# Two pairs of chains in place of four single ones: 512 columns a pass, and a new order

## The chip, the core and the metric

The kernel runs on one core of a Trainium2 chip. The metric is the device time of one execution in microseconds. TensorE multiplies matrices and transposes, VectorE (DVE) and ScalarE (ACT) read its results and work on them element by element, GpSimd (POOL) does small arithmetic between tiles, and SyncE issues most transfers. Each engine works through its own instructions in order, and semaphores tie the engines to each other.

## What is computed

Sixteen sequences of 256 tokens with 128 features pass through one block. A modulation (shift, scale and gate rows per sequence, from a small product with `silu(c)`) surrounds two parts.

```
h = layernorm(x) * (1 + ca) + sa
x = x + ga * attn(h)          # 4 encoder layers, then a layernorm
h = layernorm(x) * (1 + cb) + sb
x = x + gb * ffn(h)           # 8 experts, top 2 of 8, and a shared one

encoder layer:
  h = layernorm(x); q, k, v = h @ Wq + bq, h @ Wk + bk, h @ Wv + bv
  qp, kp = elu(q) + 1, elu(k) + 1           # 16 heads of 8
  x = x + (qp (kp' v) / (qp sum(kp))) @ Wo + bo
  x = x + relu(layernorm(x) @ W1 + b1) @ W2 + b2
ffn:
  coef = the two largest of softmax(h @ router), the others 0
  out = sum over experts of coef_e * (silu(h @ gate_e) * (h @ up_e)) @ down_e, and the shared expert
```

## The kernel before

One sequence is a *chain*. Four chains, A to D, are in flight at once, and a loop of four steps (`for i in range(STEPS)`) takes the sixteen sequences. Every chain has its own tiles and two of the eight PSUM banks. A token tile is 128 tokens by 128 features, two per chain.

Work of one layer for a chain, in the names that the prediction uses: `transposes(n)` (n even before attention, odd before the feed-forward part) turns the tokens; ScalarE's `transposed` copies them as `x_hi`, rounded to FP32R, and VectorE's `low_part` writes the rest as `x_lo`. A product with weights is then three FP32R passes (high by high, low weight by high, high weight by low). `project_keys` makes keys and values, `project_queries` the queries over 256 columns; `key_exps`, `query_exps` (ScalarE), `positive_keys`, `positive_queries` (VectorE) make them positive; `sums` and `masked` make the heads' sums, `attend` uses them, `divided` divides (three VectorE instructions). `out_project` transposes the result, ScalarE copies it (`att_transposed`), `out_project2` multiplies by Wo. `move` adds to the stream x on VectorE, `squares` (ScalarE) and `rstd` (GpSimd) give the norm's factor, and for even n `scale` (VectorE) applies it. `expand` makes the 512 hidden columns in two halves of two 256-column products, `relu` (ScalarE) evicts them, `contract` multiplies back, as plain fp32, which the trace shows as two passes each.

After four layers come the experts: `logits`, `logits2`, VectorE's `route` and `weights` (many small instructions), `gate` and `up` of three groups (the group 2 is the shared expert), `silu`, `gate_up`, then `coef_transposes`, `coefs`, `spread` (coefficients across features by a selecting product), `weigh`, `down` and `finish`.

The order is written out by hand, engine by engine: five lists of calls (SyncE, ScalarE, GpSimd, VectorE, TensorE), one per engine, the same in each step. An engine that waits in its list holds all that is behind it. The chains stand about a quarter of a layer apart. Queries and expand of one chain, for instance, on TensorE:

```
def project_queries(b, i, l):
    exact(b, b.ps[:, 0, 0:T], wqkv_hi[:, l, 0:D], wqkv_lo[:, l, 0:D]).then_inc(b.s_qkvps.sem, 1)
```

All matmuls have the line of the helper `mm` (L1612), so the tiles tell them apart in the profile: `ps` and a letter is the bank of a chain, `H` the hidden tile, `w_hi`, `w_lo` the expanding weights, `wgu` those of gate and up, `eqk` exponentials.

Of the kernel before, what the change touches and what calls it, by code (L numbers as in the profile page):

```python
# [8 lines left out]
F32 = mybir.dt.float32  # L9
# [8 lines left out]
P = 128  # L18
CHAINS = 4
TILES = T // P  # L20
# [12 lines left out]
EXPERT_PS = ("logits", "gate2", "up2", "gate0", "up0", "coefT", "spread0", "gate1", "up1", "spread1", "down")  # L33
EXPERT_ACT = ("exp", "silu2", "silu0", "coefT", "silu1")
EXPERT_UNITS = ("product2", "product0", "weighed0", "product1", "weighed1")
BEFORE = {0: "product2", 1: "product0"}
MOD_STEPS = 8
ROUTE_STEPS = 14
# [63 lines left out]
def program(nc, x_in, Wq, bq, Wk, bk, Wv, bv, Wo, bo, W1, b1, W2, b2, ln1_s, ln1_b, ln2_s, ln2_b, lnf_s, lnf_b,  # L102
# [3 lines left out]
    with ctx:  # L106
# [17 lines left out]
        par = sb("par", [6 * LAYERS, D])  # L124
        parT = sb("parT", [P, 6 * LAYERS])
        c_in = sb("c_in", [BATCH, D])
# [10 lines left out]
        H = sb("H", [P, CHAINS * CH * T])  # L137

# [29 lines left out]

        class Chain:
            pass  # L170

        chains = []
        for c in range(CHAINS):
            b = Chain()
            b.c = c
            n = "ABCD"[c]
            b.xe = [sb(f"x{n}{k}", [P, TILES, XW]) for k in range(2)]
# [11 lines left out]
            b.gu = sb("gu" + n, [P, 2, T])  # L189
            b.z = b.gu[:, 0, :].rearrange("p (t f) -> p t f", f=D)  # L190
            b.attT = b.gu[:, 1, :]
            b.zie = sb("zi" + n, [P, TILES, D + 1])
            b.zi = b.zie[:, :, 0:D]
            b.x_hi = sb("xhi" + n, [P, T], F32R)
            b.x_lo = sb("xlo" + n, [P, T], F32R)
            b.eqk = sb("eqk" + n, [P, 2, T])
            b.eq, b.ek = b.eqk[:, 0, :], b.eqk[:, 1, :].rearrange("p (t f) -> p t f", f=D)
            b.qp = sb("qp" + n, [P, T])
# [7 lines left out]
            b.h = H[:, c * CH * T:(c + 1) * CH * T].rearrange("p (c t) -> p c t", t=T)  # L206

            b.hs = b.qp
# [13 lines left out]
            b.coefT = sb("coefT" + n, [S_ALL, T], F32R)  # L222
            b.ps = ctx.enter_context(nc.psum_tensor("ps" + n, [P, 2, 512], F32))

            def sig(name, per, n=n):
                return Signal(sem(name + n), per)

            b.s_inrstd = sig("inrstd", 2)
            b.s_inshift = sig("inshift", 1)
            b.s_in = sig("in", 3)  # L230
            b.s_centred = sig("centred", 2)
            b.s_moved = sig("moved", LAST + 1)
            b.s_squares = sig("squares", LAST)
            b.s_rstd = sig("rstd", LAST + 2)
            b.s_normed = sig("normed", LAYERS + 1)


            b.s_biased = sig("biased", 2 * LAYERS + 1)
            b.s_tps = sig("tps", 2 * LAYERS + 1)
            b.s_xT = sig("xT", 2 * LAYERS + 1)  # L240
            b.s_x_lo = sig("xlo", 2 * LAYERS + 1)
            b.s_qkvps = sig("qkvps", 2 * LAYERS)
            b.s_exp = sig("exp", 2 * LAYERS)
            b.s_pos = sig("pos", 2 * LAYERS)
            b.s_linps = sig("linps", 2 * LAYERS)
            b.s_kv = sig("kv", LAYERS)
            b.s_att = sig("att", 4 * LAYERS)
            b.s_outps = sig("outps", 2 * LAYERS)
            b.s_attT = sig("attT", LAYERS)
            b.s_w1ps = sig("w1ps", PAIRS * LAYERS)  # L250
            b.s_h = sig("h", PAIRS * LAYERS)
            b.s_w2ps = sig("w2ps", LAYERS)
            b.s_mod = sig("mod", 2)
            b.s_route = sig("route", ROUTE_STEPS)
            b.s_eps = sig("eps", len(EXPERT_PS))
            b.s_eact = sig("eact", len(EXPERT_ACT))
            b.s_units = sig("units", len(EXPERT_UNITS))
            b.s_out = sig("out", 1)
            chains.append(b)
        AB, CD = chains[:2], chains[2:]  # L260
        A, B = AB
        C, D_ = CD
# [28 lines left out]
        s_ehigh, s_elow = sem("ehigh"), sem("elow")  # L291
# [88 lines left out]
        def _(act):  # L380
# [78 lines left out]
            def squares(b, i, n):  # L459

                if n == 1:
                    act.wait_ge(b.s_centred.sem, b.s_centred.value(i, 2))
                else:
                    act.wait_ge(b.s_moved.sem, b.s_moved.value(i, n - 1))
                unused = b.zie if n == 1 else flat(b.eqk[:, :, :])[:, 0:TILES * (D + 1)].rearrange(
                    "p (t f) -> p t f", f=D + 1)
                for t in range(TILES):
                    last = act.activation(unused[:, t, :], b.xe[i % 2][:, t, 0:1 + D], ACT.Square, scale=float(D) ** -0.5,  # L468
                                          accum_out=b.ms[:, t:t + 1])
                last.then_inc(b.s_squares.sem, 1)  # L470

            def key_exps(b, i, l):

                act.wait_ge(b.s_qkvps.sem, b.s_qkvps.value(i, 2 * l + 1))
# [4 lines left out]
            def query_exps(b, i, l):  # L479
                act.wait_ge(b.s_qkvps.sem, b.s_qkvps.value(i, 2 * l + 2))  # L480
                act.activation(b.eq, b.ps[:, 0, 0:T], ACT.Exp, bias=-1.0).then_inc(b.s_exp.sem, 1)
# [5 lines left out]
            def relu(b, i, l, k):  # L487
                act.wait_ge(b.s_w1ps.sem, b.s_w1ps.value(i, l * PAIRS + k + 1))
                if i == 0 and l == 0 and b is C:
                    act.wait_ge(s_ones, 1)  # L490
                act.activation(b.h[:, 2 * k:2 * k + 2, :], b.ps[:, k, :].rearrange("p (c t) -> p c t", t=T),  # L491
                               ACT.Relu).then_inc(b.s_h.sem, 1)

            def experts_high():
# [3 lines left out]
                               wgu[:, :, :, :].rearrange("p k c n -> p (k c n)"), ACT.Copy).then_inc(s_ehigh, 1)  # L498
# [9 lines left out]
            def router_exp(b, i):  # L508
                act.wait_ge(b.s_route.sem, b.s_route.value(i, 3))
                act.activation(b.ex[:, :, :], b.ls[:, :, :], ACT.Exp).then_inc(b.s_eact.sem, 1)  # L510

            def coefs(b, i):
                act.wait_ge(b.s_eps.sem, b.s_eps.of(EXPERT_PS, "coefT", i))
                act.activation(b.coefT[:, :], b.ps[:, 0, 0:T], ACT.Copy)\
                    .then_inc(b.s_eact.sem, 1)

            def silu(b, i, k):
                act.wait_ge(b.s_eps.sem, b.s_eps.of(EXPERT_PS, "up2" if k == 2 else f"gate{k}", i))
                if k in BEFORE:
                    act.wait_ge(b.s_units.sem, b.s_units.of(EXPERT_UNITS, BEFORE[k], i))  # L520
                width, bank = (2 * T, 1 - k) if k < PAIRS else (T, 0)
                act.activation(b.eqk[:, :, :].rearrange("p a t -> p (a t)")[:, 0:width], b.ps[:, bank, 0:width],
                               ACT.Silu).then_inc(b.s_eact.sem, 1)
# [6 lines left out]
            centre(B, 0)  # L530
            bias_rows(1)
            transposed(A, 0, 0)
            squares(B, 0, 1)
            key_exps(A, 0, 0)
            query_exps(A, 0, 0)
            transposed(B, 0, 0)
            less_wo_means(0)
            high(1)
            key_exps(B, 0, 0)
            query_exps(B, 0, 0)  # L540
            bias_high(1)
# [1626 lines left out]
```

## Time and profile before

| | |
|---|---|
| median of 3 runs | 582.92 us (582.63 to 583.69) |
| the profiled execution, first to last instruction | 581.6 us |
| TensorE busy | 558.9 us (96%), 4572 matmul records |
| weight loads | 532.6 us (92%) |
| VectorE, ScalarE, GpSimd busy | 437.6 us (75%), 398.4 us (69%), 261.8 us (45%) |
| chain that ended last | TensorE 87%, VectorE 4%, ScalarE 4%, GpSimd 3% |

Busy time is the union of an engine's instructions; a matmul's record runs from its start to the arrival of its result, while the next has already started, so start to start is the measure of a stream. Records of ScalarE and VectorE overlap in the same manner.

### The profile page before, as it was taken

The numbers are of one execution on the slowest core, as the hardware profiler recorded it, in microseconds if no ns is written. First come the engines' busy times: TensorE is split into PE (matmuls) and PEld (weight loads), VectorE is DVE, ScalarE is ACT, GpSimd is POOL, SyncE is SP. The second block draws the span as 40 slices with busy tenths as digits, with TensorE's granted clock in tenths as the row PEclk, the third lists the DMA queues.
The fourth block names the chain that finished last, engine by engine and source line by source line (L and its number), as shares of the span: only waits on it lengthen the run. The fifth ranks groups of instructions, "written<-read, shape, count | busy, mean of one in ns | idle before, by whom it ended". The sixth has DMA issues, their size and how long they took to land.

```text
span 581.6 us, 13216 instructions
## 1 busy us (share of the span) xinstructions
PE 558.9 (96%) x4572; PEld 532.6 (92%) x4572; DVE 437.6 (75%) x1543; ACT 398.4 (69%) x1395; POOL 261.8 (45%) x431
## 2 busy tenths in 40 slices
PE   6899999999999999999999999998999999999997
PEld 3588998998999999998999999998999999999896
DVE  5868677777986777777996777768897676667795
ACT  2888698886766766686585666687676666666651
POOL 4353566654323446654503446556404244355420
PEclk9999999999999999999999999999999999999999
DMA  7700523100000000000000000000000000000000
GB/s 228 214 5 0 201 50 115 68 1 2 20 2 19 1 2 2 1 2 2 2 20 20 1 2 1 1 2 2 2 19 20 2 2 1 2 2 1 2 19 18
DMA packets 11049, 15.60 MB, mean 27 GB/s; under 512 B 960, under 2 KB 8224, under 8 KB 10600
## 3 DMA queue, kind: packets, MB, share of 16 engines
q1 hardware_dynamic: 8904, 12.54, 6.9%
q0 software_dynamic: 448, 1.25, 0.8%
q10 hardware_dynamic: 1632, 0.98, 0.6%
q8 instruction: 36, 0.59, 0.4%
q14 instruction: 29, 0.24, 0.1%
HBM read 12.63 MB, written 2.14 MB: 25 GB/s over the span
## 4 chain that ended last, share of the span: by engine, by line
PE 87%; DVE 4%; ACT 4%; POOL 3%; issue 1%; ACTq 1%; DVEq 0%; POOLq 0%
PE psA L1612 21%; PE psB L1612 20%; PE psC L1612 20%; PE psD L1612 18%; PE psC L1684 1%; PE psB L1684 1%; PE psA L1684 1%; PE psD L1684 1%; PE psC L1735 1%; PE psD L1735 1%; PE psB L1735 1%; PE psA L1735 0%; ACT H L491 0%; POOL xA L839 0%; POOL rstdC L841 0%
## 5 line engine op out<-in xcount | busy, mean ns | idle before, releaser
L841 POOL TENSOR_TENSOR rstdA<-msA,neghalf 128x2 f32<-128x2 f32 x20 | 14.3, 716 | 68.6 <-ACT eqkA L468 65.4
L841 POOL TENSOR_TENSOR rstdD<-msD,neghalf 128x2 f32<-128x2 f32 x20 | 14.0, 698 | 58.6 <-ACT ziD L468 52.7
L1612 PE MATMUL psA<-w,H 128*128 128x128 f32 x256 | 33.1, 275 | 0.0
L1612 PE MATMUL psC<-w,H 128*128 128x128 f32 x256 | 33.1, 275 | 0.0
L1612 PE MATMUL psD<-w,H 128*128 128x128 f32 x256 | 32.4, 275 | 0.0
L1612 PE MATMUL psB<-w,H 128*128 128x128 f32 x256 | 31.8, 275 | 0.0
L1612 PEld LDWEIGHTS psA<-w,H 128*128 128x128 f32 x256 | 31.0, 192 | 0.0
L1612 PEld LDWEIGHTS psC<-w,H 128*128 128x128 f32 x256 | 30.9, 192 | 0.0
L1612 PEld LDWEIGHTS psD<-w,H 128*128 128x128 f32 x256 | 30.6, 192 | 0.0
L1612 PEld LDWEIGHTS psB<-w,H 128*128 128x128 f32 x256 | 30.3, 192 | 0.0
L468 ACT ACTIVATE eqkA<-xA 128x129 f32<-128x129 f32 x64 | 19.4, 308 | 15.6 <-DVE xA L1196 9.9
L841 POOL TENSOR_TENSOR rstdC<-msC,neghalf 128x2 f32<-128x2 f32 x20 | 14.0, 700 | 28.6 <-ACT eqkC L468 25.6
L491 ACT ACTIVATE H<-psB 128x512 f32<-128x512 f32 x32 | 18.1, 594 | 8.9 <-PE psB L1612 8.9
L491 ACT ACTIVATE H<-psD 128x512 f32<-128x512 f32 x32 | 18.0, 586 | 7.8 <-PE psD L1612 7.8
L485 ACT ACTIVATE guA<-psA 128x256 f32<-128x256 f32 x16 | 6.1, 383 | 24.3 <-PE psA L1735 24.3
L468 ACT ACTIVATE eqkC<-xC 128x129 f32<-128x129 f32 x64 | 19.5, 307 | 4.0 <-DVE xC L1191 2.0
L841 POOL TENSOR_TENSOR rstdB<-msB,neghalf 128x2 f32<-128x2 f32 x20 | 13.9, 693 | 15.7 <-ACT eqkB L468 13.1
L468 ACT ACTIVATE eqkB<-xB 128x129 f32<-128x129 f32 x64 | 19.4, 309 | 1.8 <-DVE xB L1191 0.9
L858 POOL TENSOR_TENSOR xD<-xD,b_all 128x256 f32<-128x256 f32 x16 | 10.9, 682 | 21.0 <-PE psD L1684 21.0
L468 ACT ACTIVATE eqkD<-xD 128x129 f32<-128x129 f32 x64 | 19.3, 310 | 0.2
L1612 PE MATMUL psB<-xhiB,w_hi 128*128 128x256 f32 x64 | 19.3, 323 | 0.0
L491 ACT ACTIVATE H<-psA 128x512 f32<-128x512 f32 x32 | 18.8, 619 | 0.7
(588 smaller groups left out, 2384.7 us busy)
## 6 DMA issues: line engine op xcount, KB each, us to landing
M<-modulation_rows SPq DMA_DIRECT2D x2, 1280.0 KB, 8.2
M<-modulation_rows SPq DMA_DIRECT2D x1, 2560.0 KB, 8.7
out<-X SPq DMA_DIRECT2D x16, 128.0 KB, 1.9
M<-in_attn_W SPq DMA_DIRECT2D x3, 256.0 KB, 4.0
X<-in_attn_x_in ACTq DMA_DIRECT2D x2, 256.0 KB, 3.5
M<-in_attn_W ACTq DMA_DIRECT2D x1, 256.0 KB, 3.6
wo<-in_attn_Wo POOLq DMA_DIRECT2D x1, 256.0 KB, 4.7
wm<-in_wmod SPq DMA_DIRECT2D x1, 256.0 KB, 4.2
```

Of the source, the lines that this page charges most:

```text
L468: last = act.activation(unused[:, t, :], b.xe[i % 2][:, t, 0:1 + D], ACT.Square, scale=float(D) ** -0.5, accum_out=b.ms[:, t:t + 1])
L485: act.activation(b.attT, b.ps[:, 1, 0:T], ACT.Copy).then_inc(b.s_attT.sem, 1)
L491: act.activation(b.h[:, 2 * k:2 * k + 2, :], b.ps[:, k, :].rearrange("p (c t) -> p c t", t=T), ACT.Relu).then_inc(b.s_h.sem, 1)
L841: pool.tensor_tensor(b.rstd[:, :], b.ms[:, :], neghalf[:, :], ALU.pow).then_inc(b.s_rstd.sem, 1)
L858: pool.tensor_tensor(x(b, i), x(b, i), w[:, l:l + 1, :].to_broadcast([P, TILES, D]), ALU.add)\
L1612: return pe.matmul(o, lhsT, rhs, start=start, stop=stop)
L1684: last = pe.transpose(b.ps[:, n % 2, t * P:(t + 1) * P], src[:, t, :], ident)
L1735: last = pe.transpose(b.ps[:, 1, t * P:(t + 1) * P], b.att[:, t, :], ident)
```

## The change

Chains A and B become the pair AB, C and D the pair CD. A pair has four banks, and its `x_hi`, `x_lo`, exponentials, queries, products and hidden tiles lie side by side, chain by chain. Queries, expand, gate, up and spread are issued once for both chains, 512 columns a pass, each into a bank of its own. What evicts them (`query_exps`, `positive_queries`, `relu`, `silu`, `gate_up`, `weigh`, `coefs`) takes 512 columns too, and waits on semaphores of the pair. Transposes, keys, sums, attend, the two output products, contract, logits and down remain per chain. The sets of semaphores change with it, two small input tiles move into H, the discarded output of `squares` goes elsewhere, and all the lists are written anew: the chains of a pair run next to each other, the pairs about half a layer apart.

The core of the diff (the lists are shown from layer 0 to layer 2 for TensorE, without the folding of weights in the first step):

```diff
-            def exact(b, o, w_hi, w_lo):
-                mm(o, w_hi, b.x_hi[:, :], stop=False)
-                mm(o, w_lo, b.x_hi[:, :], start=False, stop=False)
-                return mm(o, w_hi, b.x_lo[:, :], start=False)
+            def wide(w, outs, low, sem):
+                x_hi, x_lo = flat(w.x_hi[:, :, :]), flat(w.x_lo[:, :, :])
+                for o, w_hi, w_lo in outs:
+                    mm(o, w_hi, x_hi, stop=False)
+                    mm(o, w_lo, x_hi, start=False, stop=False)
+                if low is not None:
+                    for b in w.chains:
+                        pe.wait_ge(b.s_x_lo.sem, low(b))
+                for o, w_hi, w_lo in outs:
+                    mm(o, w_hi, x_lo, start=False).then_inc(sem, 1)
...
-            def project_queries(b, i, l):
-                exact(b, b.ps[:, 0, 0:T], wqkv_hi[:, l, 0:D], wqkv_lo[:, l, 0:D]).then_inc(b.s_qkvps.sem, 1)
+            def project_queries(w, i, l):
+                wide(w, [(bank(w, 0, 0), wqkv_hi[:, l, 0:D], wqkv_lo[:, l, 0:D])], None, w.s_wide.sem)
...
+            def expand(w, i, l, k):
+                if k == 0:
+                    for b in w.chains:
+                        pe.wait_ge(b.s_xT.sem, b.s_xT.value(i, 2 * l + 2))
...
+                wide(w, [(bank(w, k, j), w1_hi[:, l, c * P:(c + 1) * P], w1_lo[:, l, c * P:(c + 1) * P])
+                         for j, c in enumerate((2 * k, 2 * k + 1))],
+                     (lambda b: b.s_x_lo.value(i, 2 * l + 2)) if k == 0 else None, w.s_wide.sem)
...
-            def relu(b, i, l, k):
+            def relu(w, i, l, c):
+                act.wait_ge(w.s_wide.sem, w.s_wide.value(i, l * (1 + CH) + c + 2))
...
+                act.activation(w.h[:, c, :], bank(w, c // 2, c % 2), ACT.Relu).then_inc(w.s_qexp_h.sem, 1)
...
             def contract(b, i, l, k):
-                pe.wait_ge(b.s_h.sem, b.s_h.value(i, l * PAIRS + k + 1))
+                pe.wait_ge(b.pair.s_qexp_h.sem, b.pair.s_qexp_h.value(i, l * (1 + CH) + 2 * k + 3))
...
+            def coef_transposes(w, i):
+                pe.wait_ge(w.s_units.sem, w.s_units.of(EXPERT_UNITS, "product00", i))
+                for b in w.chains:
+                    pe.wait_ge(b.s_route.sem, b.s_route.value(i, b.s_route.per))
```

TensorE's list after the change, in reading order:

```
layer 0: keys(D,0) transposes(A,1) queries(CD,0) transposes(B,1) sums(C,0) sums(D,0)
  expand(AB,0,0) expand(AB,0,1) attend(C,0) attend(D,0) contract(B,0,0) contract(B,0,1)
  contract(A,0,0) contract(A,0,1) out_project(C,0) out_project(D,0) out_project2(C,0)
  transposes(B,2) out_project2(D,0) transposes(A,2) keys(B,1) transposes(C,1) keys(A,1)
  queries(AB,1) transposes(D,1) sums(B,1) sums(A,1) expand(CD,0,0) expand(CD,0,1) attend(A,1)
  contract(C,0,0) contract(C,0,1) out_project(A,1) attend(B,1) contract(D,0,0) contract(D,0,1)
  out_project(B,1) out_project2(A,1) transposes(C,2) out_project2(B,1)
layer 1: keys(C,1) transposes(D,2) transposes(A,3) transposes(B,3) keys(D,1) queries(CD,1)
  expand(AB,1,0) expand(AB,1,1) sums(D,1) contract(B,1,0) attend(D,1) sums(C,1) contract(B,1,1)
  contract(A,1,0) contract(A,1,1) out_project(D,1) attend(C,1) out_project2(D,1) out_project(C,1)
  transposes(B,4) transposes(A,4) out_project2(C,1) keys(B,2) keys(A,2) queries(AB,2) sums(B,2)
  sums(A,2) transposes(D,3) transposes(C,3) attend(B,2) attend(A,2) expand(CD,1,0) out_project(B,2)
  expand(CD,1,1) out_project2(B,2) out_project(A,2) contract(C,1,0) out_project2(A,2) ...
layer 2: ... contract(A,2,1) sums(D,2) attend(C,2) transposes(B,6) attend(D,2) out_project(C,2) keys(B,3) ...
layer 3: ... out_project(D,3) out_project(C,3) contract(A,3,0) out_project2(D,3) out_project2(C,3)
  contract(A,3,1) transposes(D,7) transposes(C,7) expand(CD,3,0) expand(CD,3,1) logits(B)
  contract(D,3,0) logits(A) contract(D,3,1) logits2(B) logits2(A) contract(C,3,0) contract(C,3,1)
experts: gate(AB,2) up(AB,2) gate(AB,0) up(AB,0) coef_transposes(AB) spread(AB,0) gate(AB,1) up(AB,1)
  logits(C) logits(D) spread(AB,1) down(A,0) logits2(C) logits2(D) gate(CD,2) up(CD,2) gate(CD,0)
  down(A,1) up(CD,0) down(B,0) coef_transposes(CD) down(B,1) spread(CD,0) gate(CD,1) ...
```

## Rows read from the trace of the kernel before

**Rows 1.** The page: busy times, granted clock by slices, chain by engine.
```profile
PE 558.9 (96%) x4572; PEld 532.6 (92%) x4572; DVE 437.6 (75%) x1543; ACT 398.4 (69%) x1395; POOL 261.8 (45%) x431
...
PEclk9999999999999999999999999999999999999999
...
PE 87%; DVE 4%; ACT 4%; POOL 3%; issue 1%; ACTq 1%; DVEq 0%; POOLq 0%
```

**Rows 2.** Windows of 20 us: busy us and (instructions) of each engine.
```profile
120.00:140.00 20.00, 18.51 (x154) 17.53 (x153) 15.20 (x63) 15.20 (x54) 9.58 (x16) 1.00 0.01 2
...
200.00:220.00 20.00, 20.00 (x172) 19.73 (x171) 15.57 (x54) 13.89 (x53) 10.26 (x16) 1.00 0.01 1
```

**Rows 3.** Time line of TensorE in layer 1: start us, us, what, passes.
```profile
201.98 0.28 PE L1612 MATMUL psA<-xhiA,w_hi 128*128 128x256 f32 x1
202.10 0.27 PE L1612 MATMUL psA<-xhiA,w_lo 128*128 128x256 f32 x1
...
205.13 0.65 PE L1612 MATMUL psC<-kvC,qpC 128*128 128x144 f32 x4
205.62 1.05 PE L1612 MATMUL psA<-w,H 128*128 128x128 f32 x8
...
208.78 0.38 PE L1735 MATMUL psC<-K,attC 128*128 128x128 f32 x2
```

**Rows 4.** The router's matmuls (tile wr) of A, in two steps.
```profile
L1612 PE MATMUL psA<-wr,kpA x4: 256/256/277, 133.6 to 134.0; 128*128 128x8 f32 x4
...
L1612 PE MATMUL psA<-wr,kpA x4: 256/256/277, 269.6 to 270.0; 128*128 128x8 f32 x4
```

**Rows 5.** FP32R passes of 384 and 512 columns (folding of weights): min/median/max ns.
```profile
L1612 PE MATMUL psA<-wgu_lo,unit x2: 440/440/441, 27.5 to 57.3; 2*128 2x384 f32 x2
...
L1612 PE MATMUL psB<-wgu_lo,unit x2: 493/496/500, 30.3 to 62.5; 2*128 2x512 f32 x2
```

**Rows 6.** Matmuls by form, one operand of A each: count | busy us, mean ns.
```profile
L1612 PE MATMUL psA<-xhiA,w_hi 128*128 128x256 f32 x64 | 17.3, 293 | 0.0
...
L1612 PE MATMUL psA<-xhiA,wgu_hi 128*128 128x256 f32 x40 | 11.6, 307 | 0.0
...
L1612 PE MATMUL psA<-xhiA,wqkv_hi 128*128 128x256 f32 x16 | 4.5, 280 | 0.0
...
L1612 PE MATMUL psA<-coefTA,sel_hi 128*128 128x256 f32 x16 | 3.2, 281 | 0.0
```

**Rows 7.** Time line of VectorE: moves, scale, division, low part.
```profile
199.94 0.61 DVE L1196 SCALAR_TENSOR_TENSOR xD<-psD,rstdD,xD 128x128 f32<-128x128 f32 x2 [0.60 <-PE psD L1612]
...
200.91 0.41 DVE L1191 TENSOR_TENSOR xB<-psB,xB 128x256 f32<-128x256 f32 x1
...
202.10 0.42 DVE L1131 TENSOR_TENSOR xnD<-xD,rstdD 128x254 f32<-128x254 f32 x1
...
206.34 0.18 DVE L1174 TENSOR_SCALAR denC<-psC 128x32 f32<-128x32 f32 x1
...
206.95 0.43 DVE L1178 TENSOR_TENSOR attC<-psC,rdenC 128x256 f32<-128x256 f32 x1
207.35 0.42 DVE L1147 TENSOR_TENSOR xloB<-psB,xhiB 128x256 fp32r<-128x256 f32 x1
```

**Rows 8.** Time line of ScalarE: first and last instruction of squares, a transposed copy.
```profile
202.37 0.32 ACT L468 ACTIVATE eqkB<-xB 128x129 f32<-128x129 f32 x1
...
202.87 0.20 ACT L468 ACTIVATION_READ_ACCUMULATOR eqkB<-xB 128x1 f32 x1
...
206.93 0.39 ACT L445 ACTIVATE xhiB<-psB 128x256 fp32r<-128x256 f32 x1 [1.02 <-PE psB L1684]
```

**Rows 9.** Time line of GpSimd: one rstd.
```profile
210.52 0.70 POOL L841 TENSOR_TENSOR rstdA<-msA,neghalf 128x2 f32<-128x2 f32 x1 [6.03 <-ACT eqkA L468]
```

**Rows 10.** Time line of VectorE: first and last instruction of the experts' weights.
```profile
141.45 0.17 DVE L1276 TENSOR_REDUCE sumA<-exA 128x2 f32<-128x16 f32 x1
...
142.54 0.17 DVE L1285 TENSOR_TENSOR columnsB<-coefB,columnsB 128x16 fp32r<-128x16 f32 x1
```

More of the change, by code:

```diff
@@ L1789, in logits2 @@
                     last = mm(b.ps[:, 1, t * EXPERTS:(t + 1) * EXPERTS], b.xT[:, t * P:(t + 1) * P], wr[:, :])
-                last.then_inc(b.s_eps.sem, 1)
-            def two(b, w, k, bank, first, low=None):
-                high_then_low(b, [(b.ps[:, bank, first + j * T:first + (j + 1) * T], wgu_hi[:, w, c, :], wgu_lo[:, w, c, :])
-                                  for j, c in enumerate(range(2 * k, min(2 * k + 2, CH + 1)))], low)\
-                    .then_inc(b.s_eps.sem, 1)
-            def gate(b, i, k):
+                last.then_inc(b.s_logits_down.sem, 1)
@@ L1798, in gate, with units @@
+            def units(w, n, k, banks, low=None):
+                wide(w, [(bank(w, *o), wgu_hi[:, n, c, :], wgu_lo[:, n, c, :]) for o, c in zip(banks, range(2 * k, CH + 1))],
+                     low, w.s_eps.sem)
+            def gate(w, i, k):
                 if k == 2:
-                    two(b, 0, k, 0, 0, b.s_x_lo.value(i, 2 * LAYERS + 1))
+                    units(w, 0, k, ((0, 0),), lambda b: b.s_x_lo.value(i, 2 * LAYERS + 1))
                 elif k == 0:
-                    pe.wait_ge(b.s_route.sem, b.s_route.value(i, 1))
@@ L1946, in _ @@
-                sums(D_, i, 1)
-                expand(B, i, 1, 0)
+                out_project2(D_, i, 1)
                 out_project(C, i, 1)
-                attend(D_, i, 1)
-                expand(B, i, 1, 1)
+                transposes(B, i, 4)
+                transposes(A, i, 4)
                 out_project2(C, i, 1)
-                contract(B, i, 1, 0)
-                out_project(D_, i, 1)
-                contract(B, i, 1, 1)
-                transposes(A, i, 4)
-                out_project2(D_, i, 1)
@@ L1968, in _ @@
+                sums(B, i, 2)
+                sums(A, i, 2)
+                transposes(D_, i, 3)
+                transposes(C, i, 3)
+                attend(B, i, 2)
+                attend(A, i, 2)
+                expand(CD, i, 1, 0)
+                out_project(B, i, 2)
+                expand(CD, i, 1, 1)
+                out_project2(B, i, 2)
+                out_project(A, i, 2)
                 contract(C, i, 1, 0)
-                sums(B, i, 2)
+                out_project2(A, i, 2)
@@ L2011, in _ @@
+                transposes(C, i, 5)
+                sums(B, i, 3)
+                transposes(D_, i, 5)
                 sums(A, i, 3)
-                project_keys(B, i, 3)
-                project_queries(B, i, 3)
+                expand(CD, i, 2, 0)
+                expand(CD, i, 2, 1)
+                attend(B, i, 3)
                 contract(C, i, 2, 0)
+                contract(C, i, 2, 1)
+                out_project(B, i, 3)
                 attend(A, i, 3)
-                transposes(D_, i, 5)
@@ L2050, in _ @@
                 out_project(D_, i, 3)
+                out_project(C, i, 3)
+                contract(A, i, 3, 0)
                 out_project2(D_, i, 3)
+                out_project2(C, i, 3)
+                contract(A, i, 3, 1)
+                transposes(D_, i, 7)
                 transposes(C, i, 7)
+                expand(CD, i, 3, 0)
+                expand(CD, i, 3, 1)
+                logits(B, i)
+                contract(D_, i, 3, 0)
                 logits(A, i)
-                expand(C, i, 3, 0)
```

1383 lines of the change are left out of this document (649 added, 734 removed).

## The prediction

> **What bounds the kernel now.** I read the page first: TensorE is busy for 96% of the span, the granted clock stays at full speed (2.4 GHz) in every slice, and 87% of the chain that ended last is TensorE [rows 1]. So its stream of passes, and the holes in it, are the time. Busy time hides holes, because a pass overlaps the next; I therefore count passes. The windows by 20 us show 172 passes in a stretch inside the layers and 154 in the one where the router of A and B begins [rows 2]. The time line of TensorE gives start to start: a 256-column FP32R pass follows the last after 0.12 us (202.10 less 201.98; over longer runs 0.1175), eight fp32 passes of `contract` take 1.05 us with a tail of 0.28, so 0.110 each, and four passes of `attend` 0.49 us, 0.122 each [rows 3].
>
> One step of the loop is 136.0 us: the router's first matmul of A stands at 133.6 in one step and at 269.6 in the next [rows 4]. It issues 1128 passes (4572 in all less some 60 of the start, over four steps): 472 FP32R, 64 of `attend`, 592 other fp32. That is 472 x 0.1175 + 64 x 0.122 + 592 x 0.110 = 128.4 us, so 7.6 us per step are holes. About 3 lie around the experts (the 18 missing passes of 120 to 140 are 2.1 of them), and 4.6 in the four layers, 1.15 a layer. Four chains, each with its own place in the order, nearly always leave something that is ready.
>
> **The wide passes.** Per chain and step, 94 passes of 256 columns become halves of wide ones: 12 of queries, 48 of expand, 30 of gate and up, 4 of spread (the rows count four steps of one operand each: 16, 64, 40, 16, and the hi, lo and low forms repeat them) [rows 6]. So 188 wide passes replace 376 per step, 752 in all. None is in the trace in that state. Two halves cost 235 ns today: that is the dear end, no gain. The cheap end is 512 columns at one per cycle of 2.4 GHz, 213 ns. The nearest rows are the folding passes: 384 columns last 440 ns, 512 last 496, so 0.44 ns a column [rows 5], and 117.5 + 256 x 0.44 = 230. I take 222, between that and the cheap end: 13 ns each (0 to 22), 2.4 us per step, 9.8 us in all. TensorE's work is then 126.0 us per step.
>
> The Trainium skill, "TensorE: Matmul & The Clock Gate", Back-to-back issue gap, gives N/2.4 + 2.5 ns for an isolated stream. By that rule a 256-column pass would take 109 and a wide one 216 ns, and pairing would save 2.5 ns a pass, 1.9 us in all. The trace does not agree on the first: it has 117.5 for 256 columns.
>
> **The other engines.** A merged query eviction on ScalarE and VectorE, one merged coefficient copy and one silu and one product fewer per pair save a fixed part of each instruction. The order of exponentials and silus also changes tables less often. Neither engine is the chain's [rows 1]: TensorE's stream hides them, so I cost this at nothing. Where that cover is gone, a merged eviction makes the first chain wait for the second's half; the holes below contain it. Loads, stores and DMA queues keep their work; the start only reorders it (within 2 us either way, I take 0).
>
> **The waits that lockstep adds.** Now a wide query pass needs both chains of the pair, and so does every expand. What a chain does between passes is unchanged, and its latencies are in the rows: transposed copy 0.39; low part 0.42; dividing 206.34 to 207.38, 1.04; move 0.42 (0.61 after contract); two squares 202.37 to 203.06, 0.70; rstd 0.70; scale 0.42 [rows 7 to 9]. A pass's result arrives some 0.17 us after the next could issue, and each hand-over takes about 0.04. So from TensorE's side:
> - attend to out_project: 0.17 + 1.04 + 0.08 = 1.29 us
> - out_project2 to the next odd transposes (move, squares, rstd): 0.17 + 0.42 + 0.70 + 0.70 + 0.18 = 2.17
> - last contract to the even transposes (with the longer move and scale): 2.82
> - transposes to the pass that reads them: 0.63
>
> Against these I set TensorE time that the new order puts between (transposes 0.22, keys 0.71, wide queries 0.67, sums 0.44, attend 0.49, out_project 0.22, out_project2 0.44, half an expand 1.33, half a contract 0.88). Before, 3.6 us stand between attend and out_project of C (205.13 to 208.78) [rows 3]. In the new order:
> - layer 1, out_project(C) behind attend(C): only out_project2(D), 0.44. Hole 0.85.
> - layer 2, out_project(C): transposes(B) and attend(D), 0.71. Hole 0.58.
> - layer 0, transposes(A, 2) behind contract(A): two out_projects, out_project2(C), transposes(B), out_project2(D), 1.54, and out_project2(C) itself waits 0.41 for its transposed copy, which only out_project(D) covers. Holes 0.41 and 0.87.
> - after layer 3, transposes(D, 7) has 1.33 of cover for 2.17, transposes(C, 7) comes 0.45 after it because C's squares and rstd queue behind D's, and expand(CD) follows at once: 0.84 + 0.45 + 0.63 = 1.9 us in one place.
> - experts of A and B: coef_transposes(AB) directly follows up(AB, 0) and waits for the product and for the weights, some 1.1 us of small instructions that already fill VectorE [rows 10]: about 0.9; the coefficient copy behind it, with nothing between it and spread, another 0.8; up(AB, 1) behind the weighing 0.6, and smaller ones 1.0.
>
> Going through layers 0 to 2 this way, with holes of 0.1 to 0.4 at keys, sums and out_project2 beside the large ones, I come to 1.3 to 3.0 us a layer; I take 2.0, 8.0 per step. The place after layer 3 and the experts give 5.2. Below: if all holes under 0.3 us are errors of this reading, 0.9 a layer and 4.0. Above: 3.0 and 6.5.
>
> The cause is one sum. Transposes to transposes, one layer of a pair in lockstep takes some 21 us of latency even with every engine free for it (it has to pass the second chain's copies, exponentials and masks before a wide pass starts), and TensorE's work per layer is 24.2 us; a single chain needs some 17. The other pair's work on ScalarE, VectorE and GpSimd queues in front of that.
>
> **The sum.** 126.0 + 8.0 + 5.2 = 139.2 us per step against 136.0: 3.2 more, 12.8 over four steps. The profiled execution spans 581.6 us and the runs have a median of 582.92, 1.3 above it; 582.9 + 12.8 = 596.
>
> **The rivals.**
> - *TensorE stays fed.* The order gives every wait its cover and the holes stay at 7.6 per step; the gain of the wide passes arrives: 583 less 9.8 is 573, and with the cheap end of 22 ns, 566. For it: VectorE and ScalarE are free for a quarter and more, and lose instructions. Against it: the covers above are shorter than the latencies. It decides where the holes per layer stay below 1.75 us with the experts as they are. If they grow, but only by the 2.4 saved, nothing changes, 583.
> - *The change doesn't do what it says:* a wide pass takes as long as two halves. Then the holes are all that is left: 13.2 - 7.6 = 5.6 per step, 605.
> - *Latency bound throughout:* the pairs pace each other and the high holes hold: 126.0 + 12 + 6.5 = 144.5 per step, 34 more, 617.
>
> **How the numbers follow.** Forecast (holes grow by more than the passes save, 588 to 610, with the no-gain rival inside, 605): 0.53. TensorE stays fed, 566 to 581: 0.30. The two cancel: 0.07. Latency bound throughout, above 610: 0.10. A measurement of this kernel can tell 0.2%, 1.2 us, from no change. So faster 0.30, same 0.07, slower 0.63. The range 570 to 612 cuts a little off both outer cases; the likeliest case alone has 588 to 610.
>
> **What would show it.** Wide passes starting 213 to 230 ns apart back to back confirm the gain; 235 refutes it. A step of about 139 us from router to router, with fewer passes per 20 us of layer than the wide ones explain, confirms the holes; a step below 134 refutes them. The holes should stand where named: before out_project(C) in layer 1, before transposes(D, 7) and (C, 7), and before coef_transposes(AB). If VectorE's or ScalarE's release is not what ends them, my latencies are wrong.

## The result and the profile after the change

The changed kernel takes 625.27 us (622.87 to 626.98, 4 runs) against 583.0: the ratio is 1.0724, 95% interval 1.0698 to 1.0749. It is 42 us slower; 596 was forecast, with 570 to 612 as the range. The profiled execution spans 625.1 us, 43.5 more than before.

The page of the changed kernel, against [rows 1]: busy times, granted clock by slices, chain by engine.

```profile
PE 580.4 (93%) x3820; PEld 498.5 (80%) x3820; DVE 453.1 (72%) x1503; ACT 388.2 (62%) x1341; POOL 262.5 (42%) x431
...
PEclk9999999999999999999999998999999999999989
...
PE 68%; DVE 18%; POOL 5%; ACT 5%; issue 3%; ACTq 0%; DVEq 0%; POOLq 0%
```

TensorE issues 752 passes fewer, the wide ones, and is the chain for 68% of the span in place of 87%; VectorE has 18% of it in place of 4%. So the chain has moved from passes to waits, most of which end with VectorE.

The router's first matmuls (now of B), against [rows 4]; the first of each step is its mark:

```profile
L1608 PE MATMUL psAB<-wr,kpB x16: 175/256/257, 143.8 to 587.2; 128*128 128x8 f32 x16
```

The first mark is 10.2 us later than before (133.6). From there to the fourth mark at 587.0 it is 443.2 us in place of 407.9, so 35.3 more in three steps (148.5, 148.8, 145.9 against 136.0 each), and what follows the last mark is 2.0 us shorter. 10.2 + 35.3 - 2.0 is the 43.5.

One step counted as the prediction counted it (every pass at its length in a stream, wide ones at 0.2325, the rest holes): the second step of the changed kernel has 127.9 us of passes and 20.9 of holes, the last one 17.9; the kernel before has 128.4 and 7.6, as the prediction said. TensorE's time line at the largest holes of that second step (start, us, what; in brackets the idle time and what ended it):

```profile
301.09 0.44 PE L1820 MATMUL psAB<-K,columnsA 128*128 128x128 f32 x2 [1.11 <-DVE guAB L1300]
...
302.43 0.73 PE L1608 MATMUL psAB<-coefTAB,sel_hi 128*128 128x512 f32 x2 [0.69 <-ACT coefTAB L542]
...
346.65 0.44 PE L1680 MATMUL psAB<-K,xnA 128*128 128x128 f32 x2 [0.73 <-DVE xnA L1131]
...
375.50 0.54 PE L1680 MATMUL psAB<-K,xnA 128*128 128x128 f32 x2 [1.03 <-DVE xnA L1131]
...
433.78 0.44 PE L1680 MATMUL psCD<-K,xD 128*128 128x128 f32 x2 [0.52 <-POOL xD L847]
434.43 0.44 PE L1680 MATMUL psCD<-K,xC 128*128 128x128 f32 x2 [0.22 <-POOL xC L847]
435.35 0.50 PE L1608 MATMUL psCD<-xhiCD,w_hi 128*128 128x512 f32 x1 [0.47 <-ACT xhiCD L471]
```

The bracket is shorter than the hole, since a record reaches past the start of the next pass. Counted from the pass before: coef_transposes(AB) 1.26 us (0.9 was forecast) and spread behind it 0.84 (0.8), transposes(A, 2) 1.00 (0.87), the place after layer 3 0.65 + 0.43 + 0.70 (1.9 in all). In layer 1 out_project(C) starts at 373.60, 1.29 us behind the end of attend(C)'s four passes, as forecast; most of that hole stands one call earlier, before out_project2(D), which waits for a copy of ScalarE. The hole of 1.26 before transposes(A, 4) was not named.

Wide passes back to back, start to start 0.23 us (over longer runs 0.232 to 0.234):

```profile
163.11 0.40 PE L1608 MATMUL psCD<-xloCD,wgu_hi 128*128 128x512 f32 x1
163.34 0.39 PE L1608 MATMUL psCD<-xhiCD,wgu_hi 128*128 128x512 f32 x1
163.57 0.40 PE L1608 MATMUL psCD<-xhiCD,wgu_lo 128*128 128x512 f32 x1
```

Two things in the trace were not in the forecast. The first is VectorE's scale, L1131, which took 0.42 us in [rows 7]. By chain, ns as min/median/max:

```profile
L1131 DVE TENSOR_TENSOR xnA<-xA,rstdA x16: 411/656/899, 14.9 to 550.9; 128x254 f32<-128x254 f32 x16
L1131 DVE TENSOR_TENSOR xnB<-xB,rstdB x16: 395/416/833, 18.6 to 547.3; 128x254 f32<-128x254 f32 x16
L1131 DVE TENSOR_TENSOR xnD<-xD,rstdD x16: 411/423/906, 29.6 to 565.8; 128x254 f32<-128x254 f32 x16
L1131 DVE TENSOR_TENSOR xnC<-xC,rstdC x16: 411/423/896, 30.6 to 563.3; 128x254 f32<-128x254 f32 x16
```

The time lines of GpSimd and VectorE ahead of the hole at 346.65 show what doubles it:

```profile
344.97 0.70 POOL L849 TENSOR_TENSOR rstdA<-msA,neghalf 128x2 f32<-128x2 f32 x1 [0.43 <-ACT kpA L494]
345.63 0.69 POOL L866 TENSOR_TENSOR xB<-xB,bo_all 128x256 f32<-128x256 f32 x1
...
345.70 0.89 DVE L1131 TENSOR_TENSOR xnA<-xA,rstdA 128x254 f32<-128x254 f32 x1 [0.32 <-POOL rstdA L849]
```

When rstd of A is done, two instructions become free at once: VectorE's scale of A, and GpSimd's next, add_bias of B, for which B's earlier scale has cleared the way. The scale starts 0.07 us behind add_bias and ends 0.28 behind its end, at 346.59. Of the 64 scales of the changed kernel 20 start while an add_bias runs, and all 20 take 0.73 to 0.91 us; the 9 that start while an instruction of 128x2 runs (8 powers, one addition) take 0.40 to 0.42. Before, 4 of 64 met an add_bias.

Scale is not alone. In the experts' part of the same step an add_bias holds the first comparison of `route`, 0.78 us in place of 0.28, and with it the chain that ends in gate, up and coef_transposes:

```profile
293.96 0.70 POOL L866 TENSOR_TENSOR xC<-xC,b_all 128x256 f32<-128x256 f32 x1
...
294.04 0.78 DVE L1250 TENSOR_TENSOR vA<-lgA 128x128 f32<-128x128 f32 x1
```

The Trainium skill, "SBUF — State Buffer", SBUF: two separate sides, says that VectorE and GpSimd share a pair of ports as an exclusive lock, which a VectorE instruction with two operands in SBUF needs against a GpSimd instruction that reads SBUF; whoever comes second waits for the other's whole instruction. For add_bias the trace agrees, with the 20 of 20 above. The power reads SBUF too, and when it comes first the trace does not agree: the scales beside it keep their 0.40 to 0.42 us.

The second is the granted clock. Windows of VectorE's and TensorE's busy time around the second fall (after the stretch and its length: PE, PEld, DVE, ACT and POOL with their instructions, then PEclk, share and rate of DMA):

```profile
372.00:374.00 2.00, 1.42 (x10) 0.97 (x9) 1.90 (x7) 1.55 (x9) 1.04 (x2) 1.00 0.00 0
374.00:376.00 2.00, 0.96 (x6) 0.71 (x6) 1.45 (x3) 0.77 (x2) 1.16 (x2) 0.92 0.00 0
376.00:378.00 2.00, 2.00 (x12) 2.00 (x11) 0.86 (x3) 1.58 (x9) 0.00 (x0) 0.50 0.00 0
378.00:380.00 2.00, 2.00 (x11) 1.86 (x11) 0.42 (x1) 1.34 (x5) 1.84 (x3) 0.72 0.00 0
```

After the hole of 1.26 us, in a stretch where TensorE was busy for 1.42 and 0.96 of 2 us, the clock stood at 0.50, the 1.2 GHz level, and 256-column passes then start 0.21 us apart. It fell three times inside the loop (at 153.8, 375.7 and 597.6, for 3.41 us each), before the change never. At half speed 3.41 us do the work of 1.7, so the three cost 5 us at most.

### The profile page after: what moved, and what is told of

The parts are those of the page before. It is cut to its first block, busy times and chain, and to the rows that moved or that the text cites. A ratio compares the mean times of both kernels' runs of the same rounds, so it can differ in the third digit from the quotient of the medians.

```text
span 625.1 us, 11637 instructions
## 1 busy us (share of the span) xinstructions
PE 580.4 (93%) x3820; PEld 498.5 (80%) x3820; DVE 453.1 (72%) x1503; ACT 388.2 (62%) x1341; POOL 262.5 (42%) x431
## 4 chain that ended last, share of the span: by engine, by line
PE 68%; DVE 18%; POOL 5%; ACT 5%; issue 3%; ACTq 0%; DVEq 0%; POOLq 0%
PE psAB L1608 32%; PE psCD L1608 31%; PE psAB L1680 2%; PE psCD L1680 1%; POOL rstdA L849 1%; DVE xnA L1131 1%; ACT eAB L494 1%; DVE xA L1197 1%; POOL xA L847 1%; DVE xD L1197 1%; POOL xB L847 1%; ACT eCD L494 1%; PE psAB L1736 1%; DVE guAB L1300 1%; DVE qpAB L1161 1%
## 5 line engine op out<-in xcount | busy, mean ns | idle before, releaser
L1608 PE MATMUL psCD<-w,H 128*128 128x128 f32 x512 | 64.0, 276 | 0.0
L1608 PE MATMUL psAB<-w,H 128*128 128x128 f32 x512 | 63.7, 275 | 0.0
L1608 PEld LDWEIGHTS psAB<-w,H 128*128 128x128 f32 x512 | 60.8, 192 | 0.3
L1608 PEld LDWEIGHTS psCD<-w,H 128*128 128x128 f32 x512 | 60.5, 192 | 0.0
L519 ACT ACTIVATE H<-psCD 128x512 f32<-128x512 f32 x64 | 34.7, 597 | 20.3 <-PE psCD L1608 20.3
L519 ACT ACTIVATE H<-psAB 128x512 f32<-128x512 f32 x64 | 34.4, 591 | 12.0 <-PE psAB L1608 12.0
L1147 DVE TENSOR_TENSOR xloCD<-psCD,xhiCD 128x256 fp32r<-128x256 f32 x64 | 26.3, 414 | 13.7 <-ACT xhiCD L471 13.5
L1147 DVE TENSOR_TENSOR xloAB<-psAB,xhiAB 128x256 fp32r<-128x256 f32 x64 | 26.4, 417 | 7.2 <-ACT xhiAB L471 6.9
L1608 PE MATMUL psCD<-xhiCD,w_hi 128*128 128x512 f32 x64 | 27.2, 425 | 2.3 <-ACT xhiCD L471 1.9
L1608 PE MATMUL psAB<-xhiAB,w_hi 128*128 128x512 f32 x64 | 26.4, 412 | 0.0
L866 POOL TENSOR_TENSOR xB<-xB,bo_all 128x256 f32<-128x256 f32 x16 | 11.2, 697 | 30.4 <-DVE xnB L1131 30.4
```

The costliest lines, as they stand in the source:

```text
L519: act.activation(w.h[:, c, :], bank(w, c // 2, c % 2), ACT.Relu).then_inc(w.s_qexp_h.sem, 1)
L866: pool.tensor_tensor(x(b, i), x(b, i), w[:, l:l + 1, :].to_broadcast([P, TILES, D]), ALU.add)\
L1147: dve.tensor_tensor(b.x_lo[:, :], whole, b.x_hi[:, :], ALU.subtract)\
L1608: return pe.matmul(o, lhsT, rhs, start=start, stop=stop)
```

## Experiments

The theory after reading the traces: the lockstep order leaves holes, the wide passes return almost nothing for them, and scale's collisions lengthen some of the holes. The rivals: the coupling of two chains (a pass waits for both) costs rather than the order; the wide passes or merged instructions themselves cost; the clock does.

**e1_split: what the wide passes are worth.**

```diff
+                def halves(o, w_part, x, first=False, last=False):
+                    for j in range(2):
+                        ins = mm(o[:, j * T:(j + 1) * T], w_part, x[:, j, :], start=first and j == 0, stop=last and j == 1)
...
-                    mm(o, w_hi, x_hi, stop=False)
+                    halves(o, w_hi, w.x_hi, True)
```

> The changed kernel with every 512-column pass (queries, expand, gate, up, spread) issued as two of 256 columns, chain by chain, behind the same waits, into the same banks and in the same order. Theory (a wide pass takes 232.5 ns against 2 x 117.5, and the time went into holes that the order leaves): 752 passes x 2.5 ns = 1.9 us more, 627, with the same holes at the same places. Rival, the prediction's term (a wide pass saves 13 ns): 10 us more, 635. Rival, the wide passes themselves hold TensorE up (a late first chain holds 512 columns, the bank is busy longer): no more time or less, 620 to 625.

Measured 626.25 us (ratio to before 1.074, 1.0707 to 1.0774): 1.0 more than the changed kernel, with the same holes (1.24, 0.85, 1.00, 1.26 at coef_transposes, spread, transposes(A, 2) and transposes(A, 4)). The 1.9 of the rows fits; the prediction's 9.8 does not. The runs of the two kernels overlap (622.87 to 626.98 and 625.87 to 627.74), so the time alone cannot tell 1.9 from nothing; the 2.5 ns rest on the rows.

**e2_order: the order without pairs.** The kernel before, its lists in the new order; shown against the lists of the changed kernel:

```diff
-                expand(AB, i, 0, 0)
+                expand(A, i, 0, 0)
+                expand(B, i, 0, 0)
...
-                relu(AB, i, 0, 0)
-                relu(AB, i, 0, 1)
+                relu(A, i, 0, 0)
+                relu(B, i, 0, 0)
```

> The kernel before, with its single chains, its 256-column passes and its own tiles, waits and evictions, but all lists in the order of the changed kernel: each call for a pair stands as two calls, first chain first. Theory (the order costs): TensorE's holes stay near 18 us a step, and the time comes to 620 to 632, since the passes cost 1.9 us more and the smaller evictions put a few tenths on ScalarE and VectorE per layer. Rival (the coupling costs: a wide pass waits for both chains, a merged eviction holds the first chain for the second): without the coupling the holes fall to the 5 to 7 us a step of the kernel before and the time to 583 to 600.

Measured 634.77 us (1.0882, 1.0823 to 1.0942), above the range. TensorE's time line has the holes at the same places:

```profile
303.04 0.44 PE L1817 MATMUL psA<-K,columnsA 128*128 128x128 f32 x2 [1.32 <-DVE guA L1285]
304.89 0.44 PE L1817 MATMUL psB<-K,columnsB 128*128 128x128 f32 x2 [1.41 <-DVE guB L1285]
...
350.70 0.44 PE L1680 MATMUL psA<-K,xnA 128*128 128x128 f32 x2 [0.72 <-DVE xnA L1120]
...
436.04 0.44 PE L1680 MATMUL psD<-K,xD 128*128 128x128 f32 x2 [0.52 <-POOL xD L836]
```

The order alone makes the kernel slow; coupling does not. With the same order and passes, the pairs (e1) are 8.5 us faster than single chains. That merged evictions do this is not shown: the profiled execution of e2 has a granted clock of 0.978 and spends 27 us inside the loop at the low level, that of e1 0.994 and 7 us, and 20 us more at half speed can cost up to 10.

**e3_reorder, e4_before_reorder: other interleavings.** They were worked out by adding up the five queues with durations as in [rows 3, 7 to 9], each of them fixed, and touch the lists of all engines; a piece of TensorE's in e3:

```diff
                 up(CD, i, 0)
-                down(B, i, 0)
-                coef_transposes(CD, i)
                 down(B, i, 1)
-                spread(CD, i, 0)
-                gate(CD, i, 1)
+                coef_transposes(CD, i)
                 if i + 1 < STEPS:
-                    transposes(B, i + 1, 0)
                     transposes(A, i + 1, 0)
+                    transposes(B, i + 1, 0)
+                spread(CD, i, 0)
+                gate(CD, i, 1)
```

> The changed kernel with its pairs, wide passes, tiles and waits as they are; in the loop's lists of all five engines each chain keeps its own sequence, and only which chain comes next is changed, so that other work stands in the holes. Theory (the holes of this order are the time): about half of the 13 us a step that were added come back, 595 to 608, and with shorter holes the granted clock falls less often. Rival (coupling: whatever the order, a pass for two chains has to wait for the later one): no better than 618. Rival (the half-speed clock is the cause of the excess): the time falls by the 5 us lost at the low clock alone, to 620.

> The kernel before with the same treatment: chains, passes and waits as they are, each chain's own sequence kept on every engine, and only the interleaving of the chains in the loop's lists changed so that less of TensorE's stream waits. Theory (order and holes are the time): the 5 to 7.6 us of holes a step shrink by a third to two thirds, 565 to 576. Rival (TensorE's stream is already as dense as these chains let it be): 581 to 585.

Measured 635.88 us (1.0901, 1.0845 to 1.0956) and 600.46 (1.0286, 1.0256 to 1.0316): both slower than what they started from. For e4 neither expectation has room for that; for e3 only the coupling ("no better than 618") has. In e3 the loop's steps hardly moved (147.7, 148.7, 146.9), but the first mark came at 156.4, 12.6 later, with the clock at the low level for 17 us of that start (from 28.5, 72.8 and 117.2), which can make up to 8.5 of it. Ten of its scales are slow, fewer than the 20 it started from, so collisions are not what makes e3 slower. In e4 the steps grew from 136.0 to 139.3 and the first mark by 9.3. Its scales, by chain:

```profile
L1133 DVE TENSOR_TENSOR xnA<-xA,rstdA x16: 411/414/1578, 14.0 to 526.0; 128x254 f32<-128x254 f32 x16
L1133 DVE TENSOR_TENSOR xnB<-xB,rstdB x16: 414/658/905, 18.1 to 529.1; 128x254 f32<-128x254 f32 x16
```

19 of its 64 scales ran into an add_bias, in place of 4. That turned the question from holes to what makes fixed durations wrong.

**e5_pool_small, e6_before_pool_small: the collision by itself.**

```diff
-                pool.tensor_tensor(x(b, i), x(b, i), w[:, l:l + 1, :].to_broadcast([P, TILES, D]), ALU.add)\
-                    .then_inc(b.s_biased.sem, 1)
+                pool.tensor_tensor(idle[:, (b.c * 6 + n % 6) * TILES:][:, 0:TILES], half[:, :], half[:, :], ALU.pow).then_inc(b.s_biased.sem, 1)
```

> The changed kernel with GpSimd's add_bias replaced by a power of a 128x2 tile of the same 0.7 us, behind the same waits and with the same signal; it leaves out adding the biases bo and b2. In the trace of the changed kernel VectorE's scale (0.42 us) takes up to 0.90 us wherever it starts while add_bias runs, and never while GpSimd's 128x2 power runs; in lockstep the second chain's scale starts exactly then. Theory (besides the order's own holes these collisions hold TensorE at the even transposes): 3 us a step come back, 613 (609 to 617), and the scale takes 0.42 us throughout. Rival (the holes come from the order alone, VectorE has the time): 622 to 626. Rival (GpSimd's queue, not the collision, is what delays): 622 to 626 as well, since its queue keeps its length.

> The same replacement in the kernel before (add_bias leaves out adding bo and b2), as the control. There few scales meet an add_bias (1.9 us of excess in all against 9.4). Theory (collisions belong to the lockstep order): 581, at most 2 us faster. Rival (the replacement itself helps, whatever the order, because the power is cheaper for its neighbours): as much faster as the changed kernel, 571.

Measured 612.17 us for e5 (1.0492, 1.0455 to 1.0530), 13.1 less than the changed kernel, and 582.84 for e6 (0.9994, 0.9974 to 1.0014), no difference. The same place of e5, GpSimd, VectorE, TensorE:

```profile
345.10 0.69 POOL L867 TENSOR_TENSOR idle<-half 128x2 f32<-128x2 f32 x1
...
345.17 0.42 DVE L1131 TENSOR_TENSOR xnA<-xA,rstdA 128x254 f32<-128x254 f32 x1 [0.31 <-POOL rstdA L850]
...
345.65 0.44 PE L1680 MATMUL psAB<-K,xnA 128*128 128x128 f32 x2 [0.25 <-DVE xnA L1131]
```

The scale starts 0.07 us behind a GpSimd instruction of the same length and takes 0.42; all 20 that do so take 0.41 to 0.43. GpSimd's queue is as long as before, so it is the collision and not the queue. The second step of e5 has 16.8 us of holes in place of 20.9, the last one 15.5 in place of 17.9. (The profiled execution of e5 took 619.0, its first mark 148.4, with the clock low for 6.8 us in its start; its steps are 144.5, 144.7 and 143.4, without a fall.)

The edit takes away every collision with add_bias, not those of scale alone. In the last step, in which neither kernel has a fall of the clock, e5 is 2.5 us shorter: 1.0 of it stands before gate(AB) and coef_transposes(AB), behind `route`, some 0.9 at transposes(A, 2) and (A, 4), behind scale, and 0.35 behind `scale_last`, which an add_bias holds as well. Four such steps are some 10 us, by estimate. The rest of the 13.1 goes with the falls of the clock, which the other four executions of e5 do not have (1.000 granted, against 0.992 to 0.996).

**e7_reorder_after2, e8_reorder_before2: interleaving again, with the collisions counted.** Edits of the same kind as in e3 and e4, in e7 for instance:

```diff
-                expand(AB, i, 3, 0)
                 sums(C, i, 3)
+                expand(AB, i, 3, 0)
                 sums(D_, i, 3)
```

> The changed kernel with its pairs, wide passes and waits, each chain's own sequence kept on every engine, and the interleaving of the chains changed again, this time with the collisions of scale and add_bias counted and with the waiting of ScalarE's table loads and of GpSimd's DMA issues as the traces show them. Theory (order and collisions are the time): 612 (606 to 617). Rival (pairs in lockstep cannot be interleaved better, every pass for two chains waits for the later one): 622 to 630. If it is slower again, as the first interleaving was (636), something that delays TensorE is still not named.

> The kernel before, interleaved anew in the same way, with the collisions counted. The first interleaving cost 17 us, and its scales took 0.53 to 0.66 us on average against 0.41 to 0.52. Theory (a dense stream needs the chains apart and scale away from add_bias): 573 (569 to 578), the first kernel here that is faster than before. Rival (TensorE's stream is already as dense as the chains let it be): 581 to 586. Rival (any order but the measured one loses): 590 to 600.

Measured 621.39 us (1.0656, 1.0623 to 1.0689) and 583.51 (1.0007, 0.9993 to 1.0020): the range of neither theory holds. Both come out at a rival, e7 just under its 622 to 630, e8 inside its 581 to 586. e8 has its scales at 0.41 to 0.42 in every chain and loses nothing now, but its 7.5 to 7.7 us of holes a step are no fewer than before: I found no order in which the stream of the kernel before is denser. e7 keeps 16.6 to 17.2 us of holes a step; its loop gains (145.1, 144.8, 144.5) and its start loses 3.9. Lockstep holes could not be filled by interleaving pairs otherwise; that no order can is not shown.

**e9_fast_rstd, e10_before_fast_rstd: a shorter path through the norm.**

```diff
-                        pool.tensor_tensor(b.xe[i % 2][:, :, X_STD], b.ms[:, :], half[:, :], ALU.pow).then_inc(b.s_rstd.sem, 1)
+                        pool.tensor_tensor(b.xe[i % 2][:, :, X_STD], half[:, :], half[:, :], ALU.add).then_inc(b.s_rstd.sem, 1)
...
-                    pool.tensor_tensor(b.rstd[:, :], b.ms[:, :], neghalf[:, :], ALU.pow).then_inc(b.s_rstd.sem, 1)
+                    pool.tensor_tensor(b.rstd[:, :], epsilon[:, :], epsilon[:, :], ALU.add).then_inc(b.s_rstd.sem, 1)
```

> The changed kernel with the power in GpSimd's rstd (0.70 us) replaced by an addition of constants on the same 128x2 tile (some 0.2 us), behind the same waits; it leaves out the norms' factors. It cuts 0.5 us from the path move, squares, rstd, transposes. Theory (in lockstep that path stands bare between a pair's last product and its next transposes): five holes of a step end with rstd or with the scale behind it (1.00, 1.26, 0.43, 0.65, 0.43 us in the step from 291.6); 0.4 to 0.5 us of each goes, 2.3 us a step, 616 (611 to 619). Rival (VectorE's and ScalarE's queues set when the next transposes are ready, not the path's latency): 622 to 626.

> The same replacement in the kernel before, as the control (it leaves out the norms' factors). Theory (single chains a quarter of a layer apart hide this path behind the work of three others): 582 to 584. Rival (the path stands on TensorE's stream there too): 0.34 us of its small holes goes at most, but if every transposes gained 0.1 us it would be 576.

Measured 619.05 us (1.0594, 1.0548 to 1.0639), just past the upper end of its range, and 587.78 (1.0085, 1.0058 to 1.0112), slower than before, which neither theory had. Of the five holes of e9 the two ahead of transposes(A) went to 0.49 and 0.64, but the next wait grew, 0.70 to 1.12:

```profile
371.60 0.44 PE L1680 MATMUL psAB<-K,xnA 128*128 128x128 f32 x2 [0.53 <-DVE xnA L1131]
...
429.49 0.50 PE L1608 MATMUL psCD<-xhiCD,w_hi 128*128 128x512 f32 x1 [0.90 <-ACT xhiCD L471]
```

So the path stands bare in lockstep, at 6 us for 0.5 us off every norm. In the staggered kernel only some 0.5 us a step go from the holes ahead of transposes, and new ones outweigh that: the steps of e10 are 137.3 in place of 136.0. Its trace shows what they are, collisions again. With the shorter rstd, GpSimd's `shift_out` and add_bias come 0.5 us earlier against VectorE and fall on the last instructions of `weights`, 0.76 and 0.62 us in place of 0.17 each, and coef_transposes(B), which waited for nothing before, waits:

```profile
278.95 0.74 POOL L866 TENSOR_TENSOR ziD<-M,X 128x256 f32<-128x256 f32 x1
...
278.97 0.76 DVE L1284 CAST columnsA<-coefA 128x16 fp32r<-128x16 f32 x1
...
281.71 0.44 PE L1821 MATMUL psB<-K,columnsB 128*128 128x128 f32 x2 [0.57 <-DVE guB L1296]
```

That is 0.7 us of the step; a `finish` that an add_bias stretches to 0.91 us, in place of 0.42, holds the low part behind it and adds 0.4 more. As a control of the path e10 is therefore spoilt: an instruction made shorter moved others into each other's way.

**e11_order_pool_small: the order without pairs and without collisions.** e2 with the lines of e5.

> The kernel before in the order of the changed one (single chains, 256-column passes), with add_bias replaced by a 128x2 power of the same 0.7 us; it leaves out adding bo and b2. Theory (the order alone makes the collisions, pairs or not): 13 us less than that order with add_bias (634.8), 620 to 624, so the order costs 38 us and the collisions 13 of its 52. Rival (collisions come from the shared tiles of a pair): no change, 633 to 636.

Measured 618.30 us (1.0587, 1.0543 to 1.0631), 16.5 less than e2 and below the 620 to 624 forecast. Its 20 scales beside the power take 0.41 to 0.43. Part of the 16.5 is the clock: 10 us at the low level inside its loop in place of 27. Against e5, its last step, the one without a fall in either, is 144.1 us against 143.4, and the passes account for 0.5 of these 0.7.

**e12_pool_order: the collision avoided, nothing left out.** GpSimd's list alone, for instance at layer 1:

```diff
                 rstd(B, i, 3)
-                add_bias(D_, i, 1)
                 rstd(A, i, 3)
-                add_bias(B, i, 3)
                 rstd(C, i, 2)
-                add_bias(A, i, 3)
-                if i == 0:
-                    fold_matrix(6)
+                add_bias(B, i, 3)
                 rstd(D_, i, 2)
-                if i == 0:
-                    fold_matrix(7)
                 add_bias(D_, i, 2)
+                add_bias(A, i, 3)
                 add_bias(C, i, 2)
```

> The changed kernel, computing all of it, with nothing but GpSimd's list in the loop changed: each chain keeps its own sequence, and add_bias is placed so that it runs less often beside a scale of another chain. Theory (the collision with add_bias is worth 13 us here, as replacing it showed): most of it comes back by placing alone, 616 (613 to 620), and the scales of A take under 0.50 us on average in place of 0.65. Rival (the gain of that replacement came from dropping the bias or from a lighter instruction, not from its place): 623 to 627.

Measured 618.78 us (1.0601, 1.0564 to 1.0637): 6.5 of the 13 come back by one engine's list alone. The scales of A and B:

```profile
L1131 DVE TENSOR_TENSOR xnA<-xA,rstdA x16: 411/423/430, 14.9 to 545.5; 128x254 f32<-128x254 f32 x16
L1131 DVE TENSOR_TENSOR xnB<-xB,rstdB x16: 397/414/1020, 18.2 to 542.0; 128x254 f32<-128x254 f32 x16
```

A's are clear of it; seven still collide, four of D with an add_bias and three of B with the in_shift that now stands there. `route` keeps its collision, and coef_transposes its hole of 1.26 us.

No version here beats the kernel before.

## Why the prediction was wrong

The direction was right, and so was the mechanism named, slower because lockstep opens holes; a second mechanism, the collisions, was missing, and the size was off by 29 us, in three terms. The way from one kernel to the other in measured steps, all with the same GpSimd edit until the last: e6 582.8, the order e11 618.3, the pairs e5 612.2, the collisions 625.3. That is +35.5, -6.1, +13.1. These are whole times, with the falls of the clock in them: e11 has three in its loop, e6 and the executions that set the time of e5 none.

- *The wide passes.* "13 ns each", 9.8 us in all, was the mis-sized gain: the rows show 2.5 ns (0.2325 against 2 x 0.1175), 1.9 us, and e1 measured 1.0. The error is 7.9 us by the rows and 8.8 by e1. I had put the value between the folding rows and one column per cycle, and the bound from the folding rows (230) was the nearer one. By the Trainium skill's rule ("TensorE: Matmul & The Clock Gate", Back-to-back issue gap), which I set aside because its 109 ns was not the trace's 117.5, pairing saves an estimated 2.5 ns a pass. The level is off here (117.5 and 232.5 ns against its 109 and 216); the saving agrees with the trace.
- *The latencies between passes.* "What a chain does between passes is unchanged, and its latencies are in the rows" failed. Scale stood there with 0.42; in lockstep it meets the partner's add_bias and takes 0.89, and the first comparison of `route` takes 0.78 in place of 0.28. I read the length of each instruction in the old order and did not ask what runs beside it in the new one. All collisions with add_bias together, with the falls of the clock that go with them, cost 13.1 us (e5), and "I cost this at nothing" for the other engines was wrong by that much.
- *The holes of the order themselves.* 13.2 us a step were forecast, 5.6 more than before; e5, without collisions, has 16.8 against the 7.5 of e6, 9.3 more. The base was right. "I take 2.0" a layer and the 5.2 behind it were too low: the named places hold, but transposes(A, 4), 0.8 us even without collisions, was not among them, and the rest is spread over many holes of half a microsecond and less. Over the whole run lockstep without collisions costs 30.4 (612.2 less 582.8, and the 1.0 of the passes) where 22.4 stood.

Two of the holes that came out as named did so partly by luck: without collisions coef_transposes(AB) has 0.83 us and transposes(A, 2) some 0.5, where 0.9 and 0.87 were forecast; the 1.26 and 1.00 of the changed kernel contain collisions that the forecast did not have.

The three errors, 8.8 + 13.1 + 8.0, are the 29 us, up to the rounding of the base. *Latency bound throughout* (617) came nearest: its 144.5 us a step is what e5 has (144.5 and 144.7, with 127.9 of passes in place of its 126.0), and what the changed kernel takes beyond that is collisions and the clock. *The change doesn't do what it says* is true in the time of a pass, nearly.

That merged evictions gain nothing, "I cost this at nothing", is not refuted: pairs are 6.1 to 8.5 us faster than single chains in the same order, but the falls of the clock differ by about as much, and in the steps without a fall (e11 and e5) little is left. The clock explains little of the 42 us: a step with a fall is 148.5 or 148.8, the last one without is 145.9, and of these 2.7 us the last interval of e5, with no fall in any step, has 1.3 as well; by this estimate some 1.4 each, 4 us in all. It falls where the holes are and falls less often where they are shorter (e5), so it is taken here as their consequence; no run sets the clock by itself.

## What to carry to other kernels

Price the gain by the difference of two measured forms before looking at what it costs: joining two passes saved 2.5 ns of 117.5 here, and a single hole of half a microsecond outweighs two hundred of them. Chains that run at different places of a layer hide each other's latency; chains in lockstep wait together, and their twin instructions meet on the two engines that disturb each other. A latency taken from the old order holds in the new one only if nothing runs beside it that holds it up: look at the longest record of a line, not only at its median. The same goes for an experiment that shortens an instruction, as e10 shows.

## What the hardware showed beyond that

- VectorE's scale (128x254, from SBUF to SBUF) waits for a running GpSimd addition of 128x256: 0.42 becomes 0.73 to 0.91 us, 20 of 20. So do the comparisons of `route` (0.28 to 0.78) and `scale_last` (0.34 to 0.69), and in e10 a cast of 128x16 beside `shift_out` (0.17 to 0.76). Not every one does: the reciprocals of 128x2 take 0.16 us at most in all 41 meetings with an add_bias. Moves and low parts, which read a tensor from PSUM, show no slow one in the changed kernel (55 meetings with an add_bias).
- A GpSimd power on 128x2, 0.70 us long, delays no scale that starts while it runs (28 of 28 in e5). The other way round it waits: the nine powers of rstd in e5 that start while a scale runs take 0.84 to 0.86 us in place of 0.69.
- The granted clock fell to 0.50 after short stretches of holes in a stream that was busy for 93% of the span, three times in the loop of the changed kernel and never in that of the kernel before.
